# Eight-head attentions with turned scores, and a last layer with each value in three 16-bit parts

**Profiler page.** The page is one execution under the profiler, slowest core; times in us unless marked ns, Lnnn a source line. Parts: engine busy times, 40 slices in busy tenths (PEclk is TensorE's granted clock), DMA queues, the critical chain, the costliest instruction groups (busy, mean ns, idle before and its releaser), DMA issues. The chain is left out here.

```text
span 2877.6 us, 46131 instructions
## 1 busy us (share of the span) xinstructions
PE 2685.8 (93%) x17958; PEld 1897.3 (66%) x17958; DVE 1427.6 (50%) x2465; ACT 991.9 (34%) x2211; POOL 305.0 (11%) x367
## 2 busy tenths in 40 slices
PE   8889979999998989799999988889999999899899
PEld 4667965666666569556666668846666663677545
DVE  4573235777777430255444452254454443799500
ACT  2352225666665213232222211232222223677200
POOL 2002021000000010100000002110000000478100
PEclk9999989999999989899999998999999999999999
DMA  9345853111111029512111024531111110122000
GB/s 301 100 133 177 299 198 80 45 31 45 31 31 45 4 70 325 172 65 67 45 66 67 34 98 172 193 107 47 64 67 45 66 50 1 59 88 81 33 1 15
DMA packets 96790, 259.97 MB, mean 90 GB/s; under 512 B 18916, under 2 KB 44232, under 8 KB 89048
## 3 DMA queue, kind: packets, MB, share of 16 engines
q1 hardware_dynamic: 85512, 240.17, 25.1%
q0 software_dynamic: 3840, 10.49, 1.1%
q10 hardware_dynamic: 7248, 6.65, 0.7%
HBM read 236.13 MB, written 21.14 MB: 89 GB/s over the span
## 5 line engine op out<-in xcount | busy, mean ns | idle before, releaser
L2206 DVE TENSOR_REDUCE buf<-acc 128x1 f32<-128x1024 f32 x128 | 150.7, 1219 | 346.4 <-PE acc L2098 346.4
L2175 ACT ACTIVATE buf<-acc,buf 128x1024 f32<-128x1024 f32 x128 | 142.7, 1115 | 343.9 <-DVE buf L2206 343.9
L2092 PE MATMUL acc<-buf 128*128 128x512 f32 x512 | 235.1, 602 | 6.0 <-ACT buf L2175 3.4
L359 PE MATMUL acc<-buf 128*128 128x256 f32 (+4 forms) x768 | 227.2, 490 | 10.4 <-PEq L89 10.4
L2120 PE MATMUL acc<-buf 128*128 128x256 f32 x1024 | 231.7, 379 | 1.5 <-ACT buf L2185 1.5
L2120 PEld LDWEIGHTS acc<-buf 128*128 128x128 f32 x1024 | 190.7, 190 | 25.7 <-issue 1.9
L359 PEld LDWEIGHTS acc<-buf 128*128 128x128 f32 (+2 forms) x768 | 133.5, 192 | 106.1 <-issue 97.9
L2222 DVE COPY buf<-acc 128x1024 f32<-128x1024 f32 x128 | 156.1, 1219 | 91.6 <-PE acc L2107 91.6
L2570 ACT ACTIVATE buf<-acc,buf 128x512 f32<-128x512 f32 x256 | 172.6, 686 | 75.0 <-DVE buf L2604 75.0
L2604 DVE TENSOR_REDUCE buf<-acc 128x1 f32<-128x512 f32 x256 | 158.9, 683 | 63.5 <-PE acc L2482 63.5
L2494 PEld LDWEIGHTS acc<-identity,buf 128*128 128x128 f32 x1024 | 114.3, 141 | 84.0 <-issue 78.2
(11 more groups left out here) (401 smaller groups left out, 4482.3 us busy)
## 6 DMA issues: line engine op xcount, KB each, us to landing
buf<-in_L_ffn_W SPq DMA_DIRECT2D x52, 1024.0 KB, 6.9
buf<-in_ctx SPq DMA_DIRECT2D x48, 768.0 KB, 4.3
buf<-in_ctxT SPq DMA_DIRECT2D x64, 512.0 KB, 5.4
buf<-in_L_ffn_w SPq DMA_DIRECT2D x36, 704.0 KB
buf<-state_rows SPq DMA_DIRECT2D x32, 512.0 KB
buf<-in_ctxT SPq DMA_DIRECT2D x96, 128.0 KB, 5.5
buf<-in_L_ffn_w SPq DMA_DIRECT2D x18, 640.0 KB
buf<-in_ctxT SPq DMA_DIRECT2D x32, 256.0 KB, 4.7
```

What stands on the lines that cost most here:

```text
L359: ins = pe.matmul(banks[n % nbanks][rows(r), 0:w], lhsT, rhs, start=(k == 0), stop=(k == len(pairs) - 1))
L2092: pe.matmul(acc_s[y][:, halves(h)], q0[:, b, 2 * r:2 * r + 2, :], ct0[x][:, halves(h)], start=True, stop=False)
L2175: act.activation(probs[u % 4][:, :], acc_s[u % 2][:, :], ACT.Exp, bias=negmax[:, u % 4:u % 4 + 1], accum_out=total[:, u % 4:u % 4 + 1]).th ...
L2206: dve.tensor_reduce(negmax[:, u % 4:u % 4 + 1], acc_s[u % 2][:, :], AX.X, ALU.max, negate=True).then_inc(max_ready, 1)
```

**Old kernel.**

| what | value |
|---|---|
| median of 3 runs | 2870.54 us (2868.66 to 2872.08) |
| profiled execution's span | 2877.6 us |
| TensorE products (PE), busy | 2685.8 us, 93% |
| TensorE weight loads (PEld), busy | 1897.3 us, 66% |
| VectorE (DVE), busy | 1427.6 us, 50% |
| ScalarE (ACT), busy | 991.9 us, 34% |
| GpSimd (POOL), busy | 305.0 us, 11% |

**Reference program.**

```python
def xattn(x, context, Wq, Wk, Wv, Wo, bo):        # x: layernorm of the rows; context: 16 x 1024 x 192
    q = (x @ Wq).reshape(B, Sq, 8, 64).transpose(0, 2, 1, 3)
    k = (context @ Wk).reshape(B, -1, 8, 64).transpose(0, 2, 1, 3)
    v = (context @ Wv).reshape(B, -1, 8, 64).transpose(0, 2, 1, 3)
    attn = softmax(einsum('bhid,bhjd->bhij', q, k) * 64 ** -0.5)
    out = einsum('bhij,bhjd->bhid', attn, v)
    return out.transpose(0, 2, 1, 3).reshape(B, Sq, 512) @ Wo + bo

def last(x, k0, k1, k2, s0, s1, s2):              # k: True/False, 512x1024, 1024x1024, 1024x256
    def _conn_dense(kernel_bool, x):
        w = jnp.where(kernel_bool, 1.0, -1.0)
        return x @ w
    h = s0 * _conn_dense(k0, jnp.concatenate([x, -x], axis=-1))
    h = s1 * _conn_dense(k1, relu(h) * 2)
    return s2 * _conn_dense(k2, relu(h) * 2)
```

**Patch.** In the attentions the scores come out turned (keys in partitions, 8 tiles of 128 keys x 256 rows, in one set of banks), so no probabilities are transposed. The maximum over a row is taken over the 8 tiles first, then turned, reduced and spread over all partitions by transposes; VectorE subtracts it and ScalarE exponentiates in place. The sums over keys are partial sums on GpSimd and a product with ones; the division comes after the value projection. In the last layer the three stages are one; weights are 16-bit, and each fp32 value is split into its upper half, the upper half of the rest, and the last rest, three 16-bit products into one bank. The output is stored in eight pieces as they are finished.

```diff
@@ -317,6 +317,11 @@
...
+                work["pool"](pool)
...
@@ -628,70 +633,156 @@
...
+def upper_half(t):
+    return t.bitcast(BF16).rearrange("p m (n two) -> p m n two", two=2)[:, :, :, 1]
...
-        W0, W1, W2 = sb(P, DC, F), sb(P, FC, F), sb(P, FC, D)
-        h1, h2 = sb(P, FC, T), sb(P, FC, T)
+        W0, W1, W2 = sb(P, DC, F, dtype=BF16), sb(P, FC, F, dtype=BF16), sb(P, FC, D, dtype=BF16)
+        whole, rest = [sb(P, FC, HALF) for _ in range(3)], [sb(P, FC, HALF) for _ in range(3)]
+        last = [sb(P, FC, HALF, dtype=BF16) for _ in range(3)]
...
+        x_rest = whole[2][:, 0:2 * DC, :].rearrange("p (k h) t -> p k (h t)", k=DC)
+        x_last = last[2][:, 0:2 * DC, :].rearrange("p (k h) t -> p k (h t)", k=DC)
+        x_parts = (upper_half(xnT[:, :, :]), upper_half(x_rest), x_last)
+        parts = [(upper_half(whole[n][:, :, :]), upper_half(rest[n][:, :, :]), last[n][:, :, :]) for n in range(3)]
+        def home(c):
+            return (0, 1, 2, 0)[c // FC], c % FC
...
+            def on_pe(pe):
...
+                    for n, x in enumerate(x_parts):
+                        if n and g % 2 == 0:
+                            pe.wait_ge((x_rested, x_lasted)[n - 1], h + 1)
+                        for c in range(4 * g, 4 * g + 4):
+                            if n == 0 and c >= 8:
+                                pe.wait_ge(evicted, c - 7)
+                            for k in range(DC):
+                                ins = pe.matmul(chunk_bank(c)[:, :], W0[:, k, tile(c % FC)], x[:, k, halves(h)],
+                                                start=(n == 0 and k == 0), stop=(n == 2 and k == DC - 1))
+                            if n == 2:
+                                ins.then_inc(filled, 1)
...
+                for c in range(CHUNKS, 2 * CHUNKS):
+                    h = c // FC - 2
+                    pe.wait_ge(evicted, c - 7)
...
+                        for n, x in enumerate(parts[h]):
+                            ins = pe.matmul(chunk_bank(c)[:, :], W1[:, k, tile(c % FC)], x[:, k, :],
+                                            start=(k == 0 and n == 0), stop=(k == FC - 1 and n == 2))
+                    ins.then_inc(filled, 1)
...
+                for j in range(NT):
...
+                        for n, x in enumerate(parts[home(c)[0]]):
+                            ins = pe.matmul(chunk_bank(j)[:, 0:D], x[:, k, tile(j % 4)], W2[:, k, :],
+                                            start=(k == 0 and n == 0), stop=(k == FC - 1 and n == 2))
+                    ins.then_inc(filled, 1)
...
+            def on_dve(dve):
...
+                for h in range(2):
+                    dve.wait_ge(act_copied, h + 1)
+                    dve.wait_ge(dve_copied, h + 1)
+                    dve.tensor_tensor(x_rest[:, :, halves(h)], xnT[:, :, halves(h)], x_parts[0][:, :, halves(h)], ALU.subtract
+                                      ).then_inc(x_rested, 1)
+                    dve.wait_ge(x_rested, h + 1)
+                    dve.tensor_tensor(x_last[:, :, halves(h)], x_rest[:, :, halves(h)], x_parts[1][:, :, halves(h)],
+                                      ALU.subtract).then_inc(x_lasted, 1)
+                for c in range(2 * CHUNKS):
+                    n, m = home(c)
+                    dve.wait_ge(evicted, c + 1)
+                    dve.tensor_tensor(rest[n][:, m, :], whole[n][:, m, :], parts[n][0][:, m, :], ALU.subtract
+                                      ).then_inc(rested, 1)
+                    if c % 2 and c < FC:
...
+                for c in range(2 * CHUNKS):
+                    n, m = home(c)
+                    act.wait_ge(filled, c + 1)
+                    act.activation(whole[n][:, m, :], chunk_bank(c)[:, :], ACT.Relu, scale=sc[:, c // CHUNKS:c // CHUNKS + 1]
+                                   ).then_inc(evicted, 1)
...
+            def on_pool(pool):
+                for c in range(2 * CHUNKS):
+                    n, m = home(c)
+                    pool.wait_ge(rested, c + 1)
+                    pool.tensor_tensor(last[n][:, m, :], rest[n][:, m, :], parts[n][1][:, m, :], ALU.subtract
+                                       ).then_inc(lasted, 1)
...
+            def on_sync(sync):
+                for j in range(NT):
+                    sync.wait_ge(finished, j + 1)
+                    sync.dma_start(chip.out[:, j, :], X[:, j, :]).then_inc(stored, 16)
+                sync.wait_ge(stored, 16 * NT)
...
+                    early={"dve": early_bits}, own=mlp, then={"act": lambda act, done: work["act"](act, done)})
...
@@ -2035,24 +2126,34 @@
...
+    TURN_AT, SPREAD_AT = 5, 7
...
+        acc_s = st.psum(P, KT, ROWS)
+        acc_tops = st.psum(P, 4, P)
         acc_m = st.psum(P, HALF)
-        acc_v = st.psum(P, HEADS // 2, P)
+        acc_v, acc_sum = st.psum(P, HEADS // 2, P), st.psum(P, HEADS // 2, P)
...
+        def key_tile(n):
+            return n // 2 % 2 * 4 + n // 4 * 2 + n % 2
...
+            for p in range(PAIRS):
+                t = probsT[p % 2]
+                for n in range(2):
+                    pool.wait_ge(exp_done, 2 * p + n + 1)
+                    pool.tensor_tensor(quarters[:, 2 * n:2 * n + 2, :], t[:, 4 * n:4 * n + 2, :], t[:, 4 * n + 2:4 * n + 4, :],
+                                       ALU.add).then_inc(adding, 1)
+                pool.wait_ge(adding, 3 * p + 2)
...
+                pool.tensor_tensor(partial[p % 2][:, :], halves_of[:, 0, :], halves_of[:, 1, :], ALU.add
+                                   ).then_inc(partial_ready, 1)
...
+                for n in range(KT):
+                    if p and n % 4 == 0:
+                        pe.wait_ge(shifted, 2 * p - 1 + n // 4)
+                    pe.matmul(acc_s[:, n, :], ct0[x][:, tile(key_tile(n))], q0[:, b, 4 * y:4 * y + 4, :],
+                              start=(n % 2 == 0), stop=False)
+                for n in range(2):
+                    for i in range(2):
+                        for h in range(2):
+                            at, k = slice(h * C1, h * C1 + C1), 2 * n + i
+                            ins = pe.matmul(acc_s[:, 4 * n + 2 * h + i, :], ct1[x][at, tile(k)],
+                                            q1[at, b, 4 * y:4 * y + 4, :], start=False, stop=(i == 1))
                     ins.then_inc(scored, 1)
...
+            def turn_most(p):
...
+                for u in range(2):
+                    ins = pe.transpose(acc_tops[:, u, :], most[:, tile(u)], ident[:, :])
+                ins.then_inc(most_turned, 1)
...
+            def spread_top(p):
...
+                for u in range(2):
+                    ins = pe.transpose(acc_tops[:, 2 + u, :], top[:, u:u + 1].broadcast_to([P, P]), ident[:, :])
+                ins.then_inc(top_spread, 1)
+            def mix_wide(p, following):
...
+                for n in range(KT):
+                    if n % 4 == 0:
+                        pe.wait_ge(exp_done, 2 * p + n // 4 + 1)
+                    if following and n == TURN_AT:
+                        turn_most(p + 1)
+                    if following and n == SPREAD_AT:
+                        spread_top(p + 1)
+                    pe.matmul(acc_m[:, 0:ROWS], ctx[x][:, key_tile(n), 0:P], probsT[y][:, n, :], start=(n == 0),
+                              stop=(n == KT - 1))
...
+            def add_up(p):
...
+                for s in range(2):
+                    ins = pe.matmul(acc_sum[s * S:s * S + S, 2 * e:2 * e + 2, at:at + S], ones[:, :],
+                                    partial[p % 2][:, tile(s)], start=True, stop=True)
+                ins.then_inc(summed, 1)
...
+                if p == 0:
+                    idle_products(chip, pe, spare, 3)
+                    turn_most(0)
+                    idle_products(chip, pe, spare, 1)
+                    spread_top(0)
+                    idle_products(chip, pe, spare, 3)
...
+                    mix_wide(p - 1, p < PAIRS)
+                    mix_rest(p - 1)
+                    add_up(p - 1)
...
-                               accum_out=total[:, u % 4:u % 4 + 1]).then_inc(exp_done, 1)
+            def copy_top(p):
+                act.wait_ge(top_spread, p + 1)
+                if p:
+                    act.wait_ge(shifted, 2 * p)
+                act.copy(most_all[:, :], acc_tops[:, 2:4, :].rearrange("p u r -> p (u r)")).then_inc(spread_copied, 1)
+            def exponent(p):
+                for n in range(2):
+                    t = probsT[p % 2][:, 4 * n:4 * n + 4, :]
+                    act.wait_ge(shifted, 2 * p + n + 1)
+                    act.activation(t, t, ACT.Exp).then_inc(exp_done, 1)
...
+            def find_most(p):
+                for n in range(2):
+                    dve.wait_ge(scored, 2 * p + n + 1)
+                    dve.tensor_reduce(most_of[n][:, :], acc_s[:, 4 * n:4 * n + 4, :].rearrange("p k r -> p r k"), AX.X, ALU.max
+                                      ).then_inc(part_most, 1)
+                dve.wait_ge(part_most, 2 * p + 2)
```

(102 more changed lines are left out.)

117 lines of the change are left out of this document (77 added, 40 removed).

**Forecast.** TensorE was taken as the limit in both eight-head attentions and dense in the last layer. 67 us from the attentions, less 8 of stalls, plus 43 from the last layer gave 102 us, hence 2768 us, range 2740 to 2810.

**Effect.** Faster: a run takes 3.5% less time than it did.

The kernel went from 2869.8 us (2868.7 to 2872.1) to 2770.9 us (2766.0 to 2774.5), a ratio of 0.965 with a 95% interval of 0.963 to 0.967, so it is 98.9 us faster (95 to 106 by the interval). The forecast was 2768 us.

The account below looks back on a forecast made before the run.

Parts of the forecast that it names:

- the two turns: Attentions, TensorE: two turns of the probabilities per pair removed, 8 transposes each, 1.09 us a turn, 2.2 us saved.
- four transposes: Attentions, TensorE: four transposes per pair added for the maximum, 4 x 0.136 = 0.55 us.
- the sums' products: Attentions, TensorE: four instructions of ones against partial sums added per pair, 4 x 0.062, 0.25 us.
- narrower scores: Attentions: scores in 256 instead of 512 columns, 3.62 us against 3.42 us, 0.2 us added per pair.
- 1.05 trusted: Attentions: of 1.2 us net per pair 1.05 counted, giving about 11.75 us a pair and 67 us over 64 pairs.
- The stalls: Attentions: 8 us charged in all for the new chain, scores to maximum to transposes to shift, hidden behind the mixing.
- just fits: Attentions: first shift ends 5.7 us after scores, second 6.9; TensorE has 6.4 and 8.2 us of other work.
- The way to slower: Attentions: strided maxima and shifts cost twice 1.22 us, TensorE waits 2.5 us a pair, 2925 us; slower 0.05.
- The factor 3/4: Last layer: three 16-bit parts cost 3/4 of the fp32 products' time; 34 us saved of 138 us.
- The condition that weight loads keep up: Last layer's last product, 128 instructions of 0.22 us: saves 7 us if weight loads keep up.
- stage and store: Last layer: fewer barriers and a split store give 4 us.
- the making of the parts: Last layer: making the 16-bit parts takes back 2 us of the saving.

**Why the prediction was right.**

**The sum and its place.** The forecast was 102 us less, in two parts, and the time came out 98.9 us less; by the profiles the parts are 59.1 us in the attentions (59 forecast) and 43.7 us in the last layer (43 forecast). The main cause is TensorE work taken away where TensorE never idles: 300 of 300 us busy at full clock in the attention, 16 transposes less per pair of units there, and three passes for four in the last layer. The granted clock was no part of it (0.977 in both profiled executions). Done alone, the new attentions gave 2813.4 us and the new last layer 2825.8 us, for 2870.2 of the kernel before. With 16 transposes put back per pair the kernel took 2878.9 us and L3_xattn 504.5 us for 479.2 before the change: all of the attentions' gain was gone and the added work showed; with the single stage kept but the products in fp32 it took 2803.0 us, and the last layer 173.8 us for 136.4.

**The attention's terms.** The forecast took off 2.2 us a pair for the two turns and added 0.55 for four transposes, 0.25 for the sums' products and 0.2 for narrower scores. Measured by starts in the traces, the turns were 0.93 + 0.97 = 1.90 us, the four transposes cost 0.64 (mixing with them 4.09 us, without 3.45), the sums 0.31 and the scores, both parts together, 0.03 (5.58 for 5.55 us); the narrow mixing was 0.10 shorter (1.80 for 1.90). That is 1.02 us, against 1.2 by the forecast's terms and 1.05 trusted. The turns were sized too large by 0.3 us: the busy time of a group, 1.09 us, overlaps the next group's start, and the distance between starts is what a pair pays. The extra for the scores was sized too large by nearly 0.2 us: the forecast took 8 x 0.43 = 3.42 us (it is 3.44) for the old ones, where its own timeline has 3.70 busy and the trace 3.63 between starts. The errors have opposite signs, and the cut from 1.2 to the trusted 1.05 had no row behind it, so that the sum meets 1.02 so closely is in part luck.

**The stalls.** 8 us were charged for the new chain from the scores to the shift. In the steady state there are none; the stages' first and last pairs cost the 5.8 us in their place: eight groups of four pairs at 54.69 and 50.64 us give 32.4 us a stage, of which 29.5 arrived, and part of what is missing is seen at the start, where the second pair's scores wait out the whole chain (10.78 us behind the first for 7.30). That the chain "just fits" was right: the forecast had the first shift end 5.7 us after the scores with 6.4 us of other work, the trace has 5.3 (1445.49 to 1450.8 us) with 6.1. But the forecast compared only this end of the chain. Its tightest place is the turn inside the mixing, where the joined maxima are ready at 1447.48 us and the transposes begin at 1447.68. One more pass of 1.22 us in it made the kernel 45.7 us slower (2816.6 us), 0.93 us in three pairs of four, while 0.43 us in front of the shift cost nothing (2767.6 us), and the turn queued two products sooner cost 36.3 us (2807.3 us).

**The way to slower.** It needed maxima and shifts across the key tiles at twice 1.22 us. They took 1.22 us each (1220 ns), so nothing of it came.

**The last layer's terms.** No 16-bit product was in the trace before. The forecast said that one takes half the time of an fp32 product's two instructions, and that three parts therefore cost 3/4 of it. That does not follow: three halves are one and a half, and the layer would have become some 80 us slower (an estimate: half of the forecast's own 138 + 29 us). The factor 3/4 needs a quarter of the fp32 product, and a quarter is what came: 0.223 us for 0.86 at 512 columns, 0.110 for 0.44 at 256. So the size was right and its stated reason wrong. Up to the last product TensorE went from 141.9 to 108.3 us, 33.6 saved for 34 forecast; but with fp32 products in the single stage that stretch took 139.1 us, so 30.8 of it are the passes and 2.8 the merging. The last product went from 27.9 to 21.1, 6.7 for 7. By the Trainium skill (TensorE: Matmul & The Clock Gate, Back-to-back issue gap) 256 columns take 262 cycles at 2.4 GHz, by estimate 109 ns; the trace agrees, with 110 ns in the last product. By the Trainium skill (FP8 and Floating Point Precision, TensorE Precision Notes) true fp32 takes four passes; here an fp32 product took 3.9 times a 16-bit one (0.86 to 0.223 us), so the trace agrees. The condition that weight loads keep up held narrowly, 98 ns in 110. The remaining 3.4 us are the earlier first product (0.9) and the split store (from VectorE's last result to the end 4.8 us before, 2.4 after). Divided by the run with fp32 products in the single stage, stage and store gave 6.3 us for 4 forecast, and the passes less the making of the parts 37.4 for 39 (41 less 2): the two errors nearly cancelled. Two parts instead of three made the kernel 2728.4 us, which shows that passes, not the making of parts, set this layer's time.

**What to carry to other kernels.**

Where an engine is busy without a gap, price a change by the distance between starts of its groups, term by term, and then ask whether the new chain of the other engines fits into its work, at every place where the chain enters that engine's queue and not at its end alone; where it does by 0.3 us, queue the engine's share of that chain as late as the chain needs. An operand that is exact in 16 bits lets an fp32 product be done in as many passes as the other operand has 16-bit parts; three for four gave 24% of this layer (43.7 of 180.1 us), and two, where fewer bits of each value are enough, 48%. Before work is given to GpSimd, look at what VectorE does in that stretch: work from on-chip memory on both at once slowed both (a sum on GpSimd from 1270 to 2278 ns, a subtraction on VectorE from 1222 to 1759 in the mean).

**What the runs showed of the hardware that was not expected.**

GpSimd and VectorE held each other up when both read from on-chip memory. In the last layer VectorE's subtraction of 128x512 took 976 ns in the mean with GpSimd beside it (692 in the median, 1524 at most) and 689 ns without. The signs of 128x1024 weights, with one input only, took 1526 ns beside GpSimd and 688 ns without. In the run with the mixing in three 16-bit products GpSimd's sum of 128x512 took 2278 ns against VectorE's subtractions and 1270 ns when it was held back until they were done. VectorE's maxima, which read the scores from the accumulation banks, stayed at 1220 ns in that last run, where GpSimd's sums ran beside them.

The single entries fit an instruction that waits until the other engine's has ended. VectorE's subtraction at 1405.83 us took 1.23 us, GpSimd's sum that started 0.05 us later took 2.31 for 1.27, and VectorE's next subtraction, which met that sum, 2.29 for 1.22. In the same way a joining of the maxima took 2.15 us for 0.42 when it started just behind a GpSimd instruction of 1.89 us. A mean hides this: no single subtraction took 1759 ns.

By the Trainium skill (SBUF — State Buffer, Who interferes with whom) the two share a port pair, and a VectorE instruction with two inputs in SBUF contends with a GpSimd one that reads it; the trace agrees, in the subtractions, sums and joining above. In the change itself it cost nothing, since VectorE was not the limit: without GpSimd in the last layer the kernel took 2769.8 us for 2770.9.

In the run with the mixing in three 16-bit products TensorE waited eleven times in 300 us for the maxima, 23.7 us in all, five times because of the joining beside GpSimd and six times behind a reciprocal of 3.35 us. The mean granted clock of that stretch was 0.96 in place of 1.00, so part of it ran at the lower of the two levels, 1.2 GHz: soon after a wait of 1.9 us a group of 24 narrow instructions took 2.57 us for 1.53, with a mean granted clock of 0.56 from 1444.2 to 1448.1 us. In the run with one more pass before the joining, where 16 waits were of 0.7 us at most, the granted clock stayed at 1.00.
